# Weight copies of an eight-core transformer kernel moved behind the x loads and into the FFN steps

## The chip, the cores and the metric

The kernel runs on 8 cores of one Trainium2 chip, each core on one batch element of 2048 tokens by 1024 features, with no traffic between cores. The metric is the device time in microseconds of the slowest core.

## The reference

```python
x = L0_attn_a_X                                   # (8, 2048, 1024), float32
x = x + dense_attention(_layernorm(x))            # causal, one head of 1024
x = x + ffn(_layernorm(x))                        # two layers, see below
x = x + top32_attention(_layernorm(x))            # causal, 16 heads of 64
x = x + ffn(_layernorm(x))                        # the same two layers, same weights

def _layer(x, wqkv, qs, ksc, wo, lg, lb, w1, b1, w2, b2):   # called for 2 layers
    q, k, v = split(shift_token(x) @ wqkv)        # 1024 x 1536
    q, k = rotary_xpos(l2norm(q) * qs, l2norm(k) * ksc)
    x = x + local_attention(q, k, v) @ wo         # window 512; 512 x 1024
    h = layernorm(shift_token(x)) * lg + lb
    a, g = split(h @ w1 + b1)                     # 1024 x 5460
    return x + (a * gelu(g)) @ w2 + b2            # 2730 x 1024
```

The names of the two attentions and of ffn are shortened here.

## The kernel before

The program has a short start (constants, rotary tables), then four stages with a barrier of all engines after each part: `attention_a` (`ln_project`, then `dense_attention`), `ffn`, `attention_b`, `ffn`. Activations are feature-major, 128 features by 512 tokens to a tile, four blocks of 512 tokens. `ln_project` loads one block of x at a time (2 MB, one buffer `xf`); the load of block b+1 waits until block b has been normalized out of `xf`. The FFN weights come as float32 and are needed as bf16: DMAs of the GpSimd queue, from DRAM to DRAM, write bf16 copies (`c_wqkv`, `c_wo`, `c_w1`, `c_w2`) once, and both FFN stages read the copies; their semaphores (`cv_...`) are waited for ahead of the first load of each. The FFN runs eight steps (layer 0 blocks 0 to 3, layer 1 blocks 0 to 3), and step i's MLP is woven with step i+1's attention on each engine. The w1 chunks (four buffers) and w2 pieces (two) are loaded by the same GpSimd queue, each as soon as its buffer is free; SyncE loads `f`, the block of x, into one of two buffers, and issues transposes, wq loads and stores.

Of the kernel before, what the change touches and what calls it, by code (L numbers as in the profile page):

```python
# [17 lines left out]
NCH = 8  # L18
# [7 lines left out]
NH1 = 22  # L26
# [432 lines left out]
def ln_project(K, kind, x_src, sink):  # L459


    nc, sem, cT, dr = K.nc, K.sem, K.c, K.dr
    st = contextlib.ExitStack()
    BL = 512
# [25 lines left out]
    def pool():  # L490
        g = nc.gpsimd
        for i, x in enumerate("qkv"):
            g.dma_start(w[i][:], dr[kind + "W" + x + "T"].rearrange(
                "(c p) e -> p c e", p=128)).then_inc(wld[i].h, 16)
        if kind == "a":
            convert_weights(K)

    def sp_load(b):
        s = nc.sync
# [541 lines left out]
    st.close()  # L1041


def convert_weights(K):

    g, dr = K.nc.gpsimd, K.dr
    for li in range(2):
        for nm in ("wqkv", "wo"):
            done = K.sem["cv_%s%d" % (nm, li)]
            g.dma_start(dr["c_" + nm][li], dr["f_" + nm][li]).then_inc(done.h, 16)  # L1050
        for c in range(NH1):
            done = K.sem["cv_w1%s%d" % ("a" if c < 11 else "b", li)]
            g.dma_start(dr["c_w1"][li, c], dr["f_w1"][li, c]).then_inc(done.h, 16)
        for e in range(NCH):
            done = K.sem["cv_w2%d" % li]
            g.dma_start(dr["c_w2"][li, e], dr["f_w2"][li, e]).then_inc(done.h, 16)


def rotary_tables(K):
# [66 lines left out]
            at += 1  # L1126


def ffn(K, x_src, x_dst):

# [2 lines left out]
    BL = 512  # L1135
    NS = 8
# [234 lines left out]
    def act_attn(i):  # L1371
        s = nc.scalar
        b = block[i]
        if layer[i] == 0:
            s.wait_ge(fld[i % 2].h, fld[i % 2].at(16 * (i // 2 + 1)))
            if i:
                s.wait_ge(qmm.h, qmm.at(12 * i))
            for q in range(4):
                act_cast(i, 2 * i, q, False)
                yield  # L1380
            act_rstd(2 * i)
            yield
        s.wait_ge(halo.h, halo.at(4 * i + 2))
        if layer[i] == 0:
            s.wait_ge(nstat.h, nstat.at(8 * i + 4))
        else:
            s.wait_ge(nstat.h, nstat.at(4 * mid[i]))
        for k in range(2):
            s.activation(hs[:, 4 * k:4 * k + 4, :], f[i % 2][:, 4 * k:4 * k + 4, 1 - k:1 - k + BL],  # L1389
                         AF.Identity).then_inc(hsc.h, 1)  # L1390
        yield
        for r in range(12):
            p, tc = r // 4, r % 4
            s.wait_ge(qmm.h, qmm.at(12 * i + r + 1))
            if p == 2:
                if tc == 0 and i:
                    s.wait_ge(sav.h, sav.at(sims[i]))
                s.activation(Vt[b % 2][:, tc, :], psA[:, r % 4, :],
                             AF.Identity).then_inc(vev.h, 1)
                yield  # L1400
                continue
            j = 8 * i + r
            if j >= 2:
                s.wait_ge(rot.h, rot.at(6 * (j - 2) + 1))
            s.activation(sq[j % 2][:], psA[:, r % 4, :], AF.Square).then_inc(qsq.h, 1)
            s.wait_ge(rot.h, rot.at(6 * j + 1))
            s.activation(n2[j % 2][:], n2[j % 2][:], AF.Ln,
                         bias=cT["eps30"][:]).then_inc(qln.h, 1)
            s.wait_ge(qln.h, qln.at(2 * j + 1))
            s.activation(n2[j % 2][:], n2[j % 2][:], AF.Exp, scale=-0.5).then_inc(qln.h, 1)  # L1410
            yield
        n = len(tiles[i])
        for hp in range(4):
            for k in range(n):
                j = sims[i] + hp * n + k
                _, _, s0, s1, _ = tiles[i][k]
                s.wait_ge(smm.h, smm.at(j + 1))
                if j >= 4:
                    s.wait_ge(sav.h, sav.at(j - 3))
                s.activation(P[j % 4][:, :, s0:s1],  # L1420
                             psA[:, 2 * (j % 2):2 * (j % 2) + 2, s0:s1],
                             AF.Exp).then_inc(sex.h, 1)
                yield
            u = 4 * i + hp
            s.wait_ge(sav.h, sav.at(sims[i] + (hp + 1) * n))
            if u:
                s.wait_ge(son.h, son.at(u))
            s.activation(rz[:], psZ[:], AF.Ln).then_inc(srz.h, 1)
            s.wait_ge(srz.h, srz.at(2 * u + 1))
            s.activation(rz[:], rz[:], AF.Exp, scale=-1.0).then_inc(srz.h, 1)  # L1430
            yield
        for e in range(NCH):
            yield
        s.wait_ge(halo.h, halo.at(4 * i + 4))
        s.wait_ge(qmm.h, qmm.at(12 * (i + 1)))
        yield
        m = mid[i]
        for q in range(4):
            act_cast(i, m, q, True)
            yield  # L1440
        act_rstd(m)
        yield
        if i:
            s.wait_ge(bmm.h, bmm.at(2 * NH1 * i))
        for q in range(4):
            s.wait_ge(lap.h, lap.at(8 * i + 2 * q + 2))
            for c in range(2):
                e = 2 * q + c
                s.activation(h2[:, e, :], lt[q % 2][:, c, :], AF.Identity,  # L1449
                             scale=lng[:, layer[i], e:e + 1],  # L1450
                             bias=lnb[:, layer[i], e:e + 1]).then_inc(lh2.h, 1)
            yield
# [76 lines left out]
    def dve_attn(i):  # L1529
        v = nc.vector  # L1530
        ft = f[i % 2]
        if layer[i] == 0:
# [13 lines left out]
                            ALU.mult).then_inc(f0.h, 1)  # L1546
            v.wait_ge(f0.h, f0.at(2 * i + 2))
            yield
        v.wait_ge(fld[i % 2].h, fld[i % 2].at(16 * (i // 2 + 1)))
        if i:  # L1550
            v.wait_ge(halo.h, halo.at(4 * i))
        dve_halo(i, cin)
# [76 lines left out]

    def sp_fload(i):
        s = nc.sync
        b = block[i]
        cols = slice(b * BL, (b + 1) * BL)
        if i >= 2:
            s.wait_ge(bo1.h, bo1.at(8 * (i - 1)))
        if layer[i] == 1:
            for k in range(2):
                s.wait_ge(sst[k].h, sst[k].at(64 * (i - 3)))  # L1640
        src = x_src if layer[i] == 0 else dr["f_C"]
        s.dma_start(f[i % 2][:, :, 1:BL + 1],
                    src[:, cols].rearrange("(c p) t -> p c t", p=128)
                    ).then_inc(fld[i % 2].h, 16)

    def sp_wload(g):
# [46 lines left out]
    def sp_mlp(i):  # L1693
        s = nc.sync
        li = layer[i]
        cols = slice(block[i] * BL, (block[i] + 1) * BL)
        for k in range(22):
            yield
        for e in range(NCH):
            k = NCH * i + e  # L1700
            rows = slice(e * 128, (e + 1) * 128)
            if li == 1:
                kx = NCH * (i - 4) + e
                if kx >= 2:
                    s.wait_ge(bo2.h, bo2.at(kx - 1))
                s.dma_start(xr[e % 2][:], x_src[rows, cols]).then_inc(xld[e % 2].h, 16)
            yield
            if li == 1:
                s.wait_ge(bo2.h, bo2.at(kx + 1))
            else:  # L1710
                s.wait_ge(bo1.h, bo1.at(k + 1))
            dst = dr["f_C"] if li == 0 else x_dst
            s.dma_start(dst[rows, cols], ro[e % 2][:]).then_inc(sst[k % 2].h, 16)
            if e == NCH - 1 and i + 2 < NS:
                sp_fload(i + 2)
            yield


# [22 lines left out]
    def pool():  # L1741
        for c in range(4):
            pool_w1(0, c)
        for e in range(2):
            pool_w2(0, e)
        for i in range(NS):
            for c in range(4, NH1):
                pool_w1(i, c)
            if i + 1 < NS:
                for c in range(4):  # L1750
                    pool_w1(i + 1, c)
            for e in range(2, NCH):
                pool_w2(i, e)
            if i + 1 < NS:
                for e in range(2):
                    pool_w2(i + 1, e)
# [8 lines left out]

    def sp():
        s = nc.sync
        sp_fload(0)
        for li in range(2):
            for dst, src in ((lng, "f_lng"), (lnb, "f_lnb"), (b2, "f_b2")):  # L1770
                s.dma_start(dst[:, li, :], dr[src][li].rearrange("(a p) -> p a", p=128),
                            allow_slow_non_contiguous=True).then_inc(bld.h, 16)
            s.dma_start(b1[:, li, :], dr["f_b1"][li]).then_inc(bld.h, 16)
        sp_wload(0)
        sp_wload(1)
        sp_fload(1)
        both(sp_attn, sp_mlp)
        for k in range(2):
            s.wait_ge(sst[k].h, sst[k].at(16 * 4 * NS))
# [15 lines left out]
                 (bo1, 8 * NS), (bo2, 32)):  # L1795
        x.n += k
    for k in range(2):
        fld[k].n += 64
        wql[k].n += 192
        rtr[k].n += 64 * NS  # L1800
        w2l[k].n += 64 * NS
# [23 lines left out]
def build_program():  # L1825
# [40 lines left out]
        build_tables(K)  # L1866
        rotary_tables(K)
    attention_a(K, dr["x_fm"], x_A)
    ffn(K, x_A, x_B)
    attention_b(K, x_B, x_A)  # L1870
    ffn(K, x_A, x_out)
    es.close()
    return nc

# [76 lines left out]
```

## Time and profile before

| what | us or share |
| --- | --- |
| median of 3 runs (lowest to highest) | 7200.85 (7199.21 to 7281.65) |
| the profiled execution: its time | 7228.6 |
| its span on the slowest core (core 3) | 7227.1 |
| spans of the eight cores | 7132.2 to 7227.1 |
| PE / DVE / ACT / POOL busy, share of the span | 56% / 50% / 33% / 23% |
| mean DMA rate | 93 GB/s |
| first matmul of `ln_project` / of `dense_attention` | at 77.9 / 598.9 |

Times are from the profile of core 3. A share is busy time over the whole span and averages stages with different limits; the DMA share of a stretch is the mean busy share of the core's 16 DMA engines, and may come out a little over 1. GB/s counts the bytes moved in the stretch.

### The profile page before, as it was taken

What the parts mean: (1) busy time and instruction counts of PE and PEld (TensorE: products, weight loads), DVE (VectorE), ACT (ScalarE), POOL (GpSimd) and SP (SyncE); (2) the same over time, 40 slices, a digit from 0 to 9 for tenths busy, and PEclk for the clock granted to TensorE, in tenths of its full rate; (3) what the DMA queues carried; (4) which work ended last, traced back from release to release, by engine and by line L of the source; (5) the groups of instructions that cost most, each with busy time, mean ns of one, the idle gap of its engine ahead of it and who ended that gap; (6) DMA issues with size and microseconds to landing.
All of it is one profiled execution on the core that took longest, in us unless ns stands there. A gap on an engine that the chain in (4) does not pass through costs nothing. (4 is left out here: it accounts for less than half of the span.)

```text
span 7227.1 us, 65414 instructions; the slowest of 8 cores (7132.2 to 7227.1 us)
## 1 busy us (share of the span) xinstructions
PE 4032.5 (56%) x19216; PEld 1655.7 (23%) x19216; DVE 3646.4 (50%) x4621; ACT 2370.8 (33%) x3328; POOL 1684.2 (23%) x1129
## 2 busy tenths in 40 slices
PE   1237468778888897412212111121036887888888
PEld 0113223333333333100000000000012333333333
DVE  2002242333322322699999999999923322332323
ACT  1112144443434423233233222232224444343441
POOL 2000000000000000256656666666510000000000
PEclk7668779888999998655555555555567998899989
DMA  7982423334443345212222222222132333443334
GB/s 125 116 107 59 124 72 117 88 116 124 135 131 107 117 141 140 64 38 55 50 49 53 55 42 49 48 54 49 36 119 64 107 101 102 134 139 119 109 114 147
DMA packets 593690, 672.02 MB, mean 93 GB/s; under 512 B 428032, under 2 KB 442368, under 8 KB 584960
## 3 DMA queue, kind: packets, MB, share of 16 engines
q0 software_dynamic: 79472, 334.66, 19.1%
q1 hardware_dynamic: 513872, 333.17, 17.7%
q8 instruction: 165, 2.70, 0.2%
q14 instruction: 181, 1.48, 0.1%
HBM read 565.87 MB, written 110.10 MB: 94 GB/s over the span
## 5 line engine op out<-in xcount | busy, mean ns | idle before, releaser
L1333 PE MATMUL f_pb<-f_h,f_w 128*128 128x512 bf16 x5632 | 1377.5, 403 | 105.5 <-ACT f_h L1449 40.1
L764 PE MATMUL b_ps<-b_K,b_Q 64*128 64x512 bf16 (+3 forms) x640 | 139.1, 503 | 1566.2 <-ACT b_S L840 1358.3
L916 DVE MAX8 b_top<-b_R 128x8 f32<-128x384 f32 (+15 forms) x768 | 955.4, 1290 | 0.3
L943 POOL TENSOR_SCALAR b_keep<-b_S,b_top 128x384 bf16<-128x384 f32 (+15 forms) x256 | 772.4, 3017 | 638.3 <-DVE b_top L916 577.9
L1610 DVE SCALAR_TENSOR_TENSOR f_ag<-f_pb,f_b,f_gt 128x512 bf16<-128x512 f32 x352 | 261.1, 750 | 1272.6 <-PE f_pb L1333 1272.5
L1729 POOL DMA_DIRECT2D f_w<-c_w x352 | 186.1, 529 | 2603.4 <-PE f_pb L1333 2525.5
L1333 PEld LDWEIGHTS f_pb<-f_h,f_w 128*128 128x128 bf16 x5632 | 562.0, 103 | 880.5 <-issue 359.9
L1345 PE MATMUL f_pb<-f_ag,f_w 128*128 128x512 bf16 x2816 | 676.0, 395 | 24.9 <-DMA f_w<-c_w 20.8
L909 DVE MATCH_REPLACE8 b_R<-b_top,b_R 128x128 f32<-128x128 f32 (+15 forms) x512 | 651.8, 1286 | 0.0
L946 POOL TENSOR_TENSOR b_P<-b_P,b_keep 128x384 bf16<-128x384 bf16 (+15 forms) x256 | 574.2, 2243 | 38.9 <-POOL b_keep L943 1.3
L1283 PE MATMUL f_pa<-f_wq,f_hs 128*128 128x512 bf16 x1536 | 393.4, 414 | 226.6 <-ACT f_hs L1389 155.7
L840 ACT ACTIVATE b_S<-b_ps 128x1024 f32<-128x1024 f32 (+7 forms) x384 | 286.7, 770 | 689.4 <-POOL b_P L946 556.0
L1420 ACT ACTIVATE f_P<-f_pa 128x1024 bf16<-128x1024 f32 x448 | 304.9, 702 | 469.0 <-PE f_pa L1234 462.3
L764 PEld LDWEIGHTS b_ps<-b_K,b_Q 64*128 64x128 bf16 x640 | 27.4, 102 | 1649.8 <-issue 1648.7
L1345 PEld LDWEIGHTS f_pb<-f_ag,f_w 128*128 128x128 bf16 x2816 | 279.0, 101 | 396.5 <-issue 137.3
L904 DVE MAX8 b_top<-b_S 128x8 f32<-128x384 f32 (+15 forms) x256 | 317.7, 1287 | 66.7 <-POOL b_P L946 49.6
L788 PE MATMUL b_o<-b_PT,b_V 128*64 128x512 bf16 (+3 forms) x640 | 153.9, 465 | 334.1 <-DMA b_PT<-b_P 334.1
L1462 ACT ACTIVATE f_gt<-f_pb,f_b 128x512 f32<-128x512 f32 x352 | 230.2, 685 | 317.0 <-PE f_pb L1333 313.9
L909 DVE MATCH_REPLACE8 b_R<-b_top,b_S 128x384 f32<-128x384 f32 (+15 forms) x256 | 325.9, 1285 | 0.0
L1619 DVE SCALAR_TENSOR_TENSOR f_ro<-f_pb,f_b,f_f 128x512 f32<-128x512 f32 x128 | 95.9, 749 | 412.1 <-PE f_pb L1345 412.1
L1739 POOL DMA_DIRECT2D f_w<-c_w x128 | 67.6, 529 | 986.3 <-PE f_pb L1345 964.4
L857 ACT ACTIVATE b_P<-b_S,b_nm 128x384 bf16<-128x384 f32 (+15 forms) x256 | 293.7, 1194 | 5.4 <-ACT b_nm L850 1.5
(175 smaller groups left out, 5128.3 us busy)
## 6 DMA issues: line engine op xcount, KB each, us to landing
f_w<-c_w POOLq DMA_DIRECT2D x352, 512.0 KB, 4.0
f_w<-c_w POOLq DMA_DIRECT2D x128, 704.0 KB, 5.3
f_wq<-c_wqkv SPq DMA_DIRECT2D x48, 1024.0 KB, 6.5
c_w<-f_w POOLq DMA_DIRECT2D x44, 512.0 KB, 236.0
f_f<-x_A SPq DMA_DIRECT2D x8, 2048.0 KB, 15.1
f_C<-f_ro SPq DMA_DIRECT2D x64, 256.0 KB, 5.2
f_f<-f_C SPq DMA_DIRECT2D x8, 2048.0 KB, 16.1
f_xr<-x_A SPq DMA_DIRECT2D x64, 256.0 KB, 4.8
```

What stands on the lines that cost most here:

```text
L840: s.activation(S[g % 3][h][:, a0:a1], ps_s[h][:, 0:a1 - a0], AF.Identity).then_inc(sev.h, 1)
L857: s.activation(P[p][h][:, 0:W], S[g % 3][h][:, 0:W], AF.Exp, bias=nmax[p][h][:], scale=iscale).then_inc(sexp.h, 1)
L904: v.max(out=L[p][h][:, 0:8], in_=S[g % 3][h][:, 0:W]).then_inc(ssel.h, 1)
L909: v.match_replace(out=R[p][h][:, 0:W], in_to_replace=L[p][h][:, 8 * r - 8:8 * r], in_values=(S[g % 3] if r == 1 else R[p])[h][:, 0:W], imm ...
L916: v.max(out=L[p][h][:, 8 * r:8 * r + 8], in_=R[p][h][:, 0:W]).then_inc(ssel.h, 1)
L943: q.tensor_scalar(keep[:, 0:W], S[g % 3][h][:, 0:W], L[p][h][:, 31:32], None, ALU.is_ge).then_inc(skp.h, 1)
L946: q.tensor_tensor(P[p][h][:, 0:W], P[p][h][:, 0:W], keep[:, 0:W], ALU.mult).then_inc(smk.h, 1)
L1283: done = t.matmul(psA[:, r % 4, :], hs[:, c, tc * 128:(tc + 1) * 128], wq[g % 2][:, c, :], start=(c == 0), stop=(c == NCH - 1))
L1333: done = t.matmul(psB[c % 2][:], w1[k % 4][:, sh, dc, :], h2[:, dc, :], start=(dc == 0), stop=(dc == NCH - 1))
L1345: done = t.matmul(psB[e % 2][:], w2[k % 2][:, c, :], ag[:, c, :], start=(c == 0), stop=(c == NH1 - 1))
L1420: s.activation(P[j % 4][:, :, s0:s1], psA[:, 2 * (j % 2):2 * (j % 2) + 2, s0:s1], AF.Exp).then_inc(sex.h, 1)
L1610: v.scalar_tensor_tensor(ag[:, c, :], psB[c % 2][:], b1[:, li, c:c + 1], gt[c % 2][:], ALU.add, ALU.mult).then_inc(bag.h, 1)
```

## The change

`convert_weights` copied both layers' weights from inside the first `ln_project`, right behind the loads of its own weights. `convert_piece(K, li, k)` now issues one of a layer's 32 copies (0: wqkv, 1: wo, 2 to 23: w1 chunks, 24 to 31: w2 pieces). The 32 of layer 0 are issued in the first `ln_project` once all four x blocks have landed. The 32 of layer 1 are issued in the first FFN call, one behind the load of each even w1 chunk from 4 to 20, nine to a step, in steps 0 to 3. Apart from that, a block of `f` is loaded by four DMAs of 0.5 MB (two of the eight feature chunks each) instead of one of 2 MB, and each part is issued when the chunks that it overwrites have been read, behind every second store of the step two before.

```diff
--- before.py
+++ after.py
@@ -493,7 +493,9 @@
             g.dma_start(w[i][:], dr[kind + "W" + x + "T"].rearrange(
                 "(c p) e -> p c e", p=128)).then_inc(wld[i].h, 16)
         if kind == "a":
-            convert_weights(K)
+            g.wait_ge(xld.h, xld.at(64))
+            for k in range(32):
+                convert_piece(K, 0, k)
 
     def sp_load(b):
         s = nc.sync
@@ -1041,19 +1043,23 @@
     st.close()
 
 
-def convert_weights(K):
+def convert_piece(K, li, k):
 
     g, dr = K.nc.gpsimd, K.dr
-    for li in range(2):
-        for nm in ("wqkv", "wo"):
-            done = K.sem["cv_%s%d" % (nm, li)]
-            g.dma_start(dr["c_" + nm][li], dr["f_" + nm][li]).then_inc(done.h, 16)
-        for c in range(NH1):
-            done = K.sem["cv_w1%s%d" % ("a" if c < 11 else "b", li)]
-            g.dma_start(dr["c_w1"][li, c], dr["f_w1"][li, c]).then_inc(done.h, 16)
-        for e in range(NCH):
-            done = K.sem["cv_w2%d" % li]
-            g.dma_start(dr["c_w2"][li, e], dr["f_w2"][li, e]).then_inc(done.h, 16)
+    if k == 0:
+        done = K.sem["cv_wqkv%d" % li]
+        g.dma_start(dr["c_wqkv"][li], dr["f_wqkv"][li]).then_inc(done.h, 16)
+    elif k == 1:
+        done = K.sem["cv_wo%d" % li]
+        g.dma_start(dr["c_wo"][li], dr["f_wo"][li]).then_inc(done.h, 16)
+    elif k < 2 + NH1:
+        c = k - 2
+        done = K.sem["cv_w1%s%d" % ("a" if c < 11 else "b", li)]
+        g.dma_start(dr["c_w1"][li, c], dr["f_w1"][li, c]).then_inc(done.h, 16)
+    else:
+        e = k - 2 - NH1
+        done = K.sem["cv_w2%d" % li]
+        g.dma_start(dr["c_w2"][li, e], dr["f_w2"][li, e]).then_inc(done.h, 16)
 
 
 def rotary_tables(K):
@@ -1126,7 +1132,7 @@
             at += 1
 
 
-def ffn(K, x_src, x_dst):
+def ffn(K, x_src, x_dst, convert):
 
 
 
@@ -1372,7 +1378,7 @@
         s = nc.scalar
         b = block[i]
         if layer[i] == 0:
-            s.wait_ge(fld[i % 2].h, fld[i % 2].at(16 * (i // 2 + 1)))
+            s.wait_ge(fld[i % 2].h, fld[i % 2].at(64 * (i // 2 + 1)))
             if i:
                 s.wait_ge(qmm.h, qmm.at(12 * i))
             for q in range(4):
@@ -1546,7 +1552,7 @@
                             ALU.mult).then_inc(f0.h, 1)
             v.wait_ge(f0.h, f0.at(2 * i + 2))
             yield
-        v.wait_ge(fld[i % 2].h, fld[i % 2].at(16 * (i // 2 + 1)))
+        v.wait_ge(fld[i % 2].h, fld[i % 2].at(64 * (i // 2 + 1)))
         if i:
             v.wait_ge(halo.h, halo.at(4 * i))
         dve_halo(i, cin)
@@ -1629,18 +1635,18 @@
 
 
 
-    def sp_fload(i):
+    def sp_fload(i, q):
         s = nc.sync
         b = block[i]
         cols = slice(b * BL, (b + 1) * BL)
         if i >= 2:
-            s.wait_ge(bo1.h, bo1.at(8 * (i - 1)))
-        if layer[i] == 1:
+            s.wait_ge(bo1.h, bo1.at(8 * (i - 2) + 2 * q + 2))
+        if layer[i] == 1 and q == 0:
             for k in range(2):
                 s.wait_ge(sst[k].h, sst[k].at(64 * (i - 3)))
         src = x_src if layer[i] == 0 else dr["f_C"]
-        s.dma_start(f[i % 2][:, :, 1:BL + 1],
-                    src[:, cols].rearrange("(c p) t -> p c t", p=128)
+        s.dma_start(f[i % 2][:, 2 * q:2 * q + 2, 1:BL + 1],
+                    src[256 * q:256 * (q + 1), cols].rearrange("(c p) t -> p c t", p=128)
                     ).then_inc(fld[i % 2].h, 16)
 
     def sp_wload(g):
@@ -1711,8 +1717,8 @@
                 s.wait_ge(bo1.h, bo1.at(k + 1))
             dst = dr["f_C"] if li == 0 else x_dst
             s.dma_start(dst[rows, cols], ro[e % 2][:]).then_inc(sst[k % 2].h, 16)
-            if e == NCH - 1 and i + 2 < NS:
-                sp_fload(i + 2)
+            if e % 2 and i + 2 < NS:
+                sp_fload(i + 2, e // 2)
             yield
 
 
@@ -1746,6 +1752,9 @@
         for i in range(NS):
             for c in range(4, NH1):
                 pool_w1(i, c)
+                k = 9 * i + c // 2 - 2
+                if convert and c % 2 == 0 and k < 32:
+                    convert_piece(K, 1, k)
             if i + 1 < NS:
                 for c in range(4):
                     pool_w1(i + 1, c)
@@ -1765,7 +1774,8 @@
 
     def sp():
         s = nc.sync
-        sp_fload(0)
+        for q in range(4):
+            sp_fload(0, q)
         for li in range(2):
             for dst, src in ((lng, "f_lng"), (lnb, "f_lnb"), (b2, "f_b2")):
                 s.dma_start(dst[:, li, :], dr[src][li].rearrange("(a p) -> p a", p=128),
@@ -1773,7 +1783,8 @@
             s.dma_start(b1[:, li, :], dr["f_b1"][li]).then_inc(bld.h, 16)
         sp_wload(0)
         sp_wload(1)
-        sp_fload(1)
+        for q in range(4):
+            sp_fload(1, q)
         both(sp_attn, sp_mlp)
         for k in range(2):
             s.wait_ge(sst[k].h, sst[k].at(16 * 4 * NS))
@@ -1795,7 +1806,7 @@
                  (bo1, 8 * NS), (bo2, 32)):
         x.n += k
     for k in range(2):
-        fld[k].n += 64
+        fld[k].n += 256
         wql[k].n += 192
         rtr[k].n += 64 * NS
         w2l[k].n += 64 * NS
@@ -1866,9 +1877,9 @@
         build_tables(K)
         rotary_tables(K)
     attention_a(K, dr["x_fm"], x_A)
-    ffn(K, x_A, x_B)
+    ffn(K, x_A, x_B, True)
     attention_b(K, x_B, x_A)
-    ffn(K, x_A, x_out)
+    ffn(K, x_A, x_out, False)
     es.close()
     return nc
```

## Rows read from the trace of the kernel before

**Rows 1.** Timeline, TensorE, first projection: start, us, group, idle before and its releaser.

```profile
223.96 1.01 PE L585 MATMUL lp_s<-lp_xb,ones_sq 128*128 128x512 bf16 x2 [107.60 <-ACT lp_xb L538]
...
432.52 1.01 PE L585 MATMUL lp_s<-lp_xb,ones_sq 128*128 128x512 bf16 x2 [159.71 <-ACT lp_xb L538]
...
525.06 1.01 PE L585 MATMUL lp_s<-lp_xb,ones_sq 128*128 128x512 bf16 x2 [43.80 <-ACT lp_xb L538]
```

**Rows 2.** DMA view, 0 to 600 us: busy tenths in 40 slices; issues, KB, us to landing.

```profile
DMA  1007799999999999999999999999999999600000
...
c_w<-f_w POOLq DMA_DIRECT2D x44, 512.0 KB, 236.0
...
lp_x<-x_fm SPq DMA_DIRECT2D x4, 2048.0 KB, 95.0
...
lp_wv<-aWvT POOLq DMA_DIRECT2D x1, 2048.0 KB, 53.8
```

**Rows 3.** Windows, first FFN: stretch, busy us by engine, granted clock, DMA share, GB/s.

```profile
1300.00:1500.00 200.00, 165.39 (x815) 67.38 (x813) 50.92 (x73) 82.67 (x112) 13.63 (x26) 0.92 0.40 119
1500.00:1700.00 200.00, 163.76 (x752) 63.79 (x751) 60.86 (x88) 76.51 (x107) 11.62 (x22) 0.80 0.28 84
```

## The prediction

> The change acts first on the projection of the first stage. There TensorE is held up by x loads that share the DMA engines with the weight copies: it idles 107.6, 159.7 and 43.8 us ahead of the statistics of blocks 1, 2 and 3 [rows 1], 311 us in all. The wv load lands at about 107 us and the engines stay full until about 520 us, so the copies of both layers take about 410 us, one layer about 205, and a 2 MB x load in their midst takes 95 us in the median [rows 2].
>
> With the copies behind the last x load these gaps nearly close, and the projection ends at about 285 us instead of 598. The copies of layer 0 then start at about 170 us and run to about 375, that is, 90 us into the dense attention. Its row loads, stores and transposes share the engines with them; I price this as 65 us of those 90 lost. First stage: 311 - 65 = 246 us gained.
>
> Layer 1's 205 us of copies move into the first four FFN steps, where the DMA engines are busy at 0.28 to 0.40 [rows 3], so there is room, about 0.6 afterwards. But they stand in the same queue as the w1 loads. A w1 piece holds it for about 5 us once in two chunks, and four buffers cover that; the wqkv piece, 9 of a layer's 61 MB read and written, holds it about 30 us, which three loaded chunks cover only half. With slower transposes and wq loads I take 45 us lost. The four-part load of f gives about nothing. Sum: 7200 - 246 + 45 = 7000 us.
>
> The strongest way to the other side: every copy in the FFN stops TensorE for all of its 205 us, the dense attention stands still for 90, and small transfers in the FFN slow down for another 60 or so, which makes 7245 us.
>
> I predict 7000 us, range 6930 to 7075, with chances of 0.84 for faster by over 2%, 0.14 for within 2%, and 0.02 for slower.

## The result and the profile after

The changed kernel takes 7004.59 us (median of four runs, 6999.6 to 7121.37), the kernel before 7241.25 us in the same set (7199.21 to 7333.88). The ratio is 0.9726, with a 95% interval of 0.9698 to 0.9754: faster by 2.7%, or 197 us of 7200. The two medians differ by more, 237 us, because runs in which one die had a lower clock stand in them; ratios leave these runs out, here and below, and where cores are left out of a mean it is for the same reason.

The head of the profile page: first TensorE's line of before, then of after, slowest core (core 2), the span and the tenths in 40 slices of 175 us.

```profile
PE   1237468778888897412212111121036887888888
```

```profile
span 7004.6 us, 65499 instructions; the slowest of 8 cores (6957.9 to 7004.6 us)
...
PE   4644587788888878122112111111036887888888
...
PEclk9867788899999989555555555555567999999999
DMA  4854344445344363122222212222142333443334
```

TensorE's busy tenths in the first slices are now 4, 6, 4, 4 where before had 1, 2, 3, 7. To see where the time went, I took the moments at which TensorE was let out of the barrier behind each part, on every core of both profiled executions, and averaged the parts over the eight cores:

| part, mean of 8 cores, us | before | after | after - before |
| --- | --- | --- | --- |
| start and first projection | 598.8 | 403.0 | -195.8 |
| dense attention | 234.4 | 238.6 | +4.2 |
| first FFN | 1876.2 | 1905.2 | +29.0 |
| second projection | 230.0 | 228.2 | -1.8 |
| top-32 attention | 2361.2 | 2359.6 | -1.6 |
| second FFN | 1871.7 | 1849.6 | -22.1 |

The differences add up to -188 us. All that is gained in the first stage is gained by the end of the projection.

Timeline of TensorE in the first projection after, to be laid beside [rows 1]: start, us, group, idle before and its releaser.

```profile
123.30 1.01 PE L587 MATMUL lp_s<-lp_xb,ones_sq 128*128 128x512 bf16 x2 [5.24 <-ACT lp_xb L540]
...
172.78 0.59 PE L587 MATMUL lp_s<-lp_xb,ones_sq 128*128 128x512 bf16 x2
...
219.74 0.59 PE L587 MATMUL lp_s<-lp_xb,ones_sq 128*128 128x512 bf16 x2
...
406.61 1.01 PE L294 MATMUL a_S<-a_K,a_Q 128*128 128x128 bf16 x8 [115.56 <-PEq L703]
```

The statistics of blocks 1, 2 and 3 now start at 123.30, 172.78 and 219.74 us; of the gaps of 107.60, 159.71 and 43.80 us one of 5.24 us is left. The last matmul of the projection ends at 291 us. Then TensorE does nothing for 115.56 us and starts the dense attention at 406.61 us (before: 598.9).

DMA view of after, 0 to 600 us, to be laid beside [rows 2]: busy tenths in 40 slices of 15 us; issues, KB each, us to landing.

```profile
DMA  1007799900300499999999999980443344443354
...
c_w<-f_w POOLq DMA_DIRECT2D x22, 512.0 KB, 91.4
lp_x<-x_fm SPq DMA_DIRECT2D x4, 2048.0 KB, 12.9
```

A 2 MB x load lands in 12.9 us instead of 95.0. The engines are nearly idle from about 120 to 210 us, except for the x loads, and full from 210 to 406 us, which is the time of layer 0's copies: about 197 us.

What holds all engines from 291 to 406 us is seen at the line of the barrier behind the projection (L703): queue and operation, count, duration in ns, start.

```profile
L703 POOLq DRAIN  x1: 184614/184614/184614, 221.7 to 221.7; - x1
L703 ACTq DRAIN  x1: 699/699/699, 277.4 to 277.4; - x1
L703 PEldq DRAIN  x1: 4075/4075/4075, 287.0 to 287.0; - x1
L703 DVEq DRAIN  x1: 698/698/698, 291.2 to 291.2; - x1
L703 SPq EVENT_SEMAPHORE  x1: 17/17/17, 406.5 to 406.5; - x1
```

ScalarE, TensorE and VectorE reach the barrier at 277.4, 287.0 and 291.2 us. GpSimd reached it first of all, at 221.7 us, while the last of the 32 copies were issued, and its drain then took 184,614 ns, to 406.3 us; the last copy had landed at 405.3 us. No engine passes before it. The same drain in the kernel before:

```profile
L701 POOLq DRAIN  x1: 433473/433473/433473, 89.3 to 89.3; - x1
```

It ended at about 523 us, 2 us after the last copy had landed and 76 us ahead of the end of the projection, and so cost nothing that could be seen.

Windows of after, the last two lines to be laid beside [rows 3]: stretch, busy us of PE, PEld, DVE, ACT and POOL, granted clock, DMA share, GB/s.

```profile
200.00:291.00 91.00, 89.08 (x413) 40.03 (x410) 23.71 (x26) 30.80 (x42) 15.49 (x32) 1.00 0.96 122
...
300.00:400.00 100.00, 0.00 (x0) 0.00 (x0) 0.00 (x0) 0.00 (x0) 0.00 (x0) 0.50 0.98 109
...
1100.00:1300.00 200.00, 160.40 (x784) 65.12 (x782) 61.93 (x91) 85.35 (x117) 15.34 (x29) 0.89 0.38 112
1300.00:1500.00 200.00, 156.59 (x743) 63.94 (x741) 69.22 (x94) 86.89 (x118) 18.55 (x35) 0.89 0.50 133
```

From 200 to 291 us, while the copies already fill the DMA engines (0.96), TensorE is busy for 89.08 of 91 us: all the loads of the projection have landed by then. In the stretch from 300 to 400 us no engine computes and DMA is at 0.98. In the first FFN (it starts at 646 us) the DMA share with layer 1's copies is 0.38 and 0.50, where before it was 0.40 and 0.28; over the first 958 us of the stage, half of it, it is 0.46 instead of 0.36.

### The profile page after: what moved, and what is told of

Its sections match the earlier page's. It is cut to its first block and busy times, and to the rows that moved or that the text cites. A ratio compares the mean times of both kernels' runs of the same rounds, so it can differ in the third digit from the quotient of the medians.

```text
span 7004.6 us, 65499 instructions; the slowest of 8 cores (6957.9 to 7004.6 us)
## 1 busy us (share of the span) xinstructions
PE 3991.2 (57%) x19216; PEld 1650.4 (24%) x19216; DVE 3644.8 (52%) x4621; ACT 2369.2 (34%) x3328; POOL 1687.9 (24%) x1129
## 5 line engine op out<-in xcount | busy, mean ns | idle before, releaser
L1339 PE MATMUL f_pb<-f_h,f_w 128*128 128x512 bf16 x5632 | 1354.6, 399 | 114.5 <-ACT f_h L1455 41.9
```

The costliest lines, as they stand in the source:

```text
L1339: done = t.matmul(psB[c % 2][:], w1[k % 4][:, sh, dc, :], h2[:, dc, :], start=(dc == 0), stop=(dc == NCH - 1))
```

## The experiments

All ran against the kernel before, which took 7201.73 us (median of nine runs) in this set. Parts are again means over the cores of one profiled execution, from one barrier to the next.

### Both layers' copies behind the x loads, none in the FFN

```diff
             g.wait_ge(xld.h, xld.at(64))
-            for k in range(32):
-                convert_piece(K, 0, k)
+            for li in range(2):
+                for k in range(32):
+                    convert_piece(K, li, k)
...
-    ffn(K, x_A, x_B, True)
+    ffn(K, x_A, x_B, False)
```

> The changed kernel, but with the copies of both layers behind the four x loads of the first projection and none in the FFN. Theory A (the barrier behind the projection holds all engines until the last queued copy has landed, so that what counts is how many copies stand ahead of it): one layer's copies took 197 us from 209 to 406 us, two take to about 600 us, the dense attention starts at about 600 us as in the kernel before (599), the first FFN, free of copies, takes about 50 us less than the changed kernel's 1905, and the whole is about 7004 + 195 - 50 = 7150 us, 0.993 of the kernel before. Theory B (it is the order behind the x loads that brought the gain, and the copies may run on beneath the dense attention): the dense attention starts at about 290 to 400 us and the whole is at or below 7000 us.

The dense attention starts at 603.4 us in the mean, 599.9 on core 3: the whole gain of the first stage is gone. Waits of core 3 up to 610 us (engine, tile and line, releaser: us in total, times, longest), and the drains at its barrier:

```profile
PE a_S L294 <- PEq L704: 309.5, 1, 309.5
```

```profile
L704 POOLq DRAIN  x2: 49402/208010/366618, 233.0 to 2695.4; - x2
...
L704 DVEq DRAIN  x2: 698/700/703, 290.6 to 2914.7; - x2
```

VectorE is through at 290.6 us, as in the changed kernel, and TensorE then waits 309.5 us for the GpSimd drain, which lasts 366.6 us. The fastest of the four runs took 7178.66 us (the fastest of the kernel before in this set 7174.46), the median is 7292.64 us; there is no ratio, so that the whole is known less well than the parts. Against the 7150 us that theory A gave, the fastest run is 29 us longer. Theory B falls. The first FFN, now free of copies, takes 1867 us (cores 0 to 5), 38 us less than with them.

### Layer 0's copies without the wait for the x loads

```diff
         if kind == "a":
-            g.wait_ge(xld.h, xld.at(64))
             for k in range(32):
                 convert_piece(K, 0, k)
```

> The changed kernel without the wait of the copies for the x loads: layer 0's copies stand right behind the projection's own weight loads, as in the kernel before, layer 1's stay in the FFN. Theory A (the gain is the move of layer 1's copies, the wait for x adds little): copies run from 107 to about 310 us and hold up the loads of blocks 1 and 2, block 3's is free, the dense attention starts at about 425 us instead of 403 to 406, the whole is about 7025 us. Theory B (the order behind the x loads is the main part): the projection keeps gaps of about 100 us or more, the dense attention starts at 500 us or later, the whole is at 7100 us or more.

The ratio to before is 0.9814 (0.9767 to 0.9862); the median of four runs was 7128.42 us and the fastest 7047.82 us. The dense attention starts at 447 us in the mean of cores 0, 1, 6 and 7 (445.8 to 447.9), between the two theories, nearer A. On the other four it starts at 466.7 to 470.7 us; there the granted clock between 330 and 440 us was 0.80 to 0.82, where cores 0, 1, 6 and 7 had 1.00, so they are left out. Timeline of TensorE, core 0, the two groups that waited for x and the first group of the attention:

```profile
228.45 1.01 PE L586 MATMUL lp_s<-lp_xb,ones_sq 128*128 128x512 bf16 x2 [111.61 <-ACT lp_xb L539]
...
325.89 1.01 PE L586 MATMUL lp_s<-lp_xb,ones_sq 128*128 128x512 bf16 x2 [47.67 <-ACT lp_xb L539]
...
447.08 0.61 PE L294 MATMUL a_S<-a_K,a_Q 128*128 128x128 bf16 x8 [1.13 <-PEq L702]
```

Two gaps are back, 111.61 and 47.67 us; the third is gone, as the copies are through at about 322 us. So with layer 1 moved and the old order, the projection is 153 us shorter than before (600 to 447 on these cores), and the wait for x adds 44 us (447 to 403). The whole bears this out: the fastest runs, 7047.82 and 6999.6 us, are 48 us apart, the two ratios, 0.9814 and 0.9726, 0.0088 or 63 us.

### Layer 0's copies issued in the dense attention

```diff
# in ln_project
-        if kind == "a":
-            g.wait_ge(xld.h, xld.at(64))
-            for k in range(32):
-                convert_piece(K, 0, k)
# in dense_attention, pool()
         g = nc.gpsimd
+        for k in range(32):
+            convert_piece(K, 0, k)
         for qb in range(4):
```

> The changed kernel with layer 0's copies issued at the start of the dense attention instead of in the projection. Theory A (115 us idle at the barrier in the changed kernel are the wait for the copies, not contention): the dense attention starts at about 292 us. How much of that is kept measures the contention by itself: the copies then run beside it from 292 to about 490 us. If small transfers slow down as much as the x loads did in the kernel before (95 us against 12), the dense attention takes some 90 us longer, ends at about 617 instead of 642 us, and the whole is about 6980 us; if it hardly feels the copies, it ends at about 535 us and the whole is about 6900 us. Rival (the idle 115 us are not from the copies): the dense attention still starts at about 400 us.

The idle time at the barrier is gone, as theory A had it: the dense attention starts at 295.7 us in the mean, and at 290.3 on the six cores with a granted clock of 1.00 in the projection (0.82 on cores 6 and 7). But it then takes 426.3 us instead of 238.6, and projection and attention together end at 722 us instead of 641.6. The ratio to before is 0.9931 (0.9849 to 1.0013), against 0.9726 of the changed kernel. The fastest of the eight runs took 7107.18 us, 108 us more than that of the changed kernel; the two parts account for 80 us of it. The kernel is slower because hardly anything of the attention goes on beside the copies, while in the changed kernel the first 82 us of them (209 to 291) run beside the projection at no cost. SyncE's DMA issues of this kernel, core 0 (a group's us run from its first start to its last end):

```profile
293.49 157.92 SPq L408 DMA_TRANSPOSE a_PT<-a_Pm  x4
451.46 0.62 SPq L420 DMA_DIRECT2D a_xt<-x_fm  x1
492.07 0.34 SPq L422 DMA_DIRECT2D x_A<-a_rt  x1
```

And those of the changed kernel, core 2, where the copies are through:

```profile
411.42 8.78 SPq L408 DMA_TRANSPOSE a_PT<-a_Pm  x4
420.25 0.57 SPq L420 DMA_DIRECT2D a_xt<-x_fm  x1
```

Issuing the four transposes of the first 512 queries, each of which waits until the one before it has landed, takes 157.92 us beside the copies and 8.78 us without them. The times to landing of all sixteen transposes, first of this kernel, then of the changed one:

```profile
DMA to landing us min/median/max: 2.6/3.9/65.9
```

```profile
DMA to landing us min/median/max: 2.3/3.1/4.3
```

The store that follows the first row load comes 40.6 us after the load's issue (4.9 us in the changed kernel, 420.25 to 425.20). The DMA view of core 0 from 293 to 452 us gives packets, MB and share for the GpSimd queue with the copies (q0) and for the queue with the transposes (q1):

```profile
q0 software_dynamic: 976, 17.37, 99.4%
q1 hardware_dynamic: 864, 0.20, 0.8%
```

A packet of the copies has 17.8 KB in the mean, one of the other queue 0.23 KB, and the two queues moved nearly as many packets each. Windows of core 0, columns as above:

```profile
340.00:390.00 50.00, 0.00 (x0) 0.00 (x0) 0.35 (x1) 0.00 (x0) 0.00 (x0) 0.50 0.97 106
390.00:440.00 50.00, 0.00 (x0) 0.00 (x0) 0.00 (x0) 0.00 (x0) 0.00 (x0) 0.50 0.99 111
440.00:490.00 50.00, 0.74 (x2) 0.29 (x3) 0.00 (x0) 0.00 (x0) 0.00 (x0) 0.50 0.95 109
```

From 340 to 490 us TensorE is busy for 0.74 us in all. From the first store at 492 us to the end of the attention at 718.5 us it is 226 us, hardly less than the whole attention takes when alone (234 and 239 us in the means above).

### A block of f in one load

The diff puts `sp_fload` and its semaphore counts back to those of the kernel before; the copies stay where the change put them.

```diff
-            s.wait_ge(bo1.h, bo1.at(8 * (i - 2) + 2 * q + 2))
+            s.wait_ge(bo1.h, bo1.at(8 * (i - 1)))
...
-        s.dma_start(f[i % 2][:, 2 * q:2 * q + 2, 1:BL + 1],
-                    src[256 * q:256 * (q + 1), cols].rearrange("(c p) t -> p c t", p=128)
+        s.dma_start(f[i % 2][:, :, 1:BL + 1],
+                    src[:, cols].rearrange("(c p) t -> p c t", p=128)
...
-            if e % 2 and i + 2 < NS:
-                sp_fload(i + 2, e // 2)
+            if e == NCH - 1 and i + 2 < NS:
+                sp_fload(i + 2)
```

> The changed kernel with a block of f loaded by one DMA of 2 MB again, as in the kernel before. Theory A (the four-part load is what made the second FFN shorter, 1872 to 1850 us in the mean of the cores): the second FFN takes about 1872 us again, the first about 1925 instead of 1905, and the whole is about 45 us longer, 7050 us. Rival (the 22 us come from the clock or from scatter between executions): both FFNs keep their 1905 and 1850 us, and the whole stays at 7005 us.

The ratio to before is 0.9802 (0.9761 to 0.9844), 0.0076 or some 55 us above that of the changed kernel, though the intervals of the two, each against its own set of runs, nearly touch. The first FFN takes 1928.4 us (changed kernel: 1905.2), the second 1865.0 (1849.6). What waits for f, and the time of its loads, all of the execution; first before, core 3, then the changed kernel, core 3, then this one, core 0:

```profile
  DMA f_f<-f_C: 34.6, 8
...
DMA to landing us min/median/max: 12.8/15.8/20.9
```

```profile
DMA to landing us min/median/max: 3.8/6.1/15.4
```

```profile
  DMA f_f<-f_C: 25.7, 6
...
DMA to landing us min/median/max: 10.9/14.0/16.9
```

In the first and the last an engine sits idle for the f load at 8 and 6 places, 34.6 and 25.7 us in all (on cores 0 and 5 of the kernel before it was 13.9 and 17.4 us, on cores 3 and 5 of this one 15.2 and 17.9); in the changed kernel there is no such line, and a quarter lands in 6.1 us in the median, where the whole block took 14 to 16. Theory A holds for the direction. The size is less certain: with f in four parts the second FFN took 1849.6 us in the changed kernel and 1863.6 us (cores 0 to 3, 6 and 7) with both layers' copies in the projection, with f in one part 1871.7 and 1865.0 us.

## Why the prediction was right in the sum, and where its steps missed

The time was forecast as 7000 us and came to 7004.59. Two of the steps missed, in opposite directions and by nearly the same amount, so that the hit within 5 us is luck. That the time fell inside the range is not: with the load of f put back to one part, the second miss taken away, the kernel took 7056.95 us, still inside 6930 to 7075.

**The main cause of the measured gain** is that one layer's weight copies, 197 us of full DMA engines (forecast 205), no longer stand ahead of the dense attention: the first projection is 196 us shorter (598.8 to 403.0 us), and the rest of the kernel together changes by +8 us. With both layers' copies behind the x loads, the projection took 603.4 us, the dense attention started no earlier than before, and the fastest run was 7178.66 us, against 7174.46 of the kernel before. So the order behind the x loads gives nothing by itself. It is worth some 45 us only once the second layer's copies are away: without it the projection took 447 us instead of 403, and the fastest run of the whole kernel 7047.82 us instead of 6999.6.

**The gaps of TensorE close: right.** They were forecast to nearly close, and the projection to end at 285 us; of 311 us, 5 are left, and the last matmul ends at 291 us. An x load lands in 12.9 us instead of 95.

**The loss behind the projection: the step that failed.** The prediction had the copies run from 170 to 375 us, 90 us into the dense attention, which would lose 65 of these 90 us, so that the first stage gained 246 us. The stage gained 192 us. Three things were off. The copies started at 209 us, since they wait for the fourth x load, which was only issued at 198.4 us, when block 2 had been normalized out of the only buffer; they ended at 406 us. The attention did not run beside them at all: the barrier behind the projection contains a drain of GpSimd that lasted 184.6 us, until the copies had landed, and TensorE stood for 115.6 us. And without a barrier in the way it does hardly better: with the copies issued inside the attention, this started at 296 us, but from 340 to 490 us TensorE was busy for 0.74 us, and the two parts ended at 722 us instead of 642. The prediction assumed that the attention keeps a quarter of its pace beside the copies; it keeps almost none, as 199 us of copies made it 188 us longer. Of the 54 us that were missed, 25 are the longer overlap (115 instead of 90 us), 25 the assumed pace, and 4 a dense attention of 238.6 instead of 234.4 us.

The traces show where the time goes. Issuing four transposes takes 157.9 us beside the copies and 8.8 us alone, as each is waited for before the next is issued, and one takes up to 65.9 us to land instead of at most 4.3. Meanwhile the queue with the transposes moved 864 packets of 0.23 KB in the mean, and the queue with the copies 976 of 17.8 KB. The Trainium skill, DMA: Bandwidth & Descriptors, section Queues, rings and completion order, says that each DMA engine takes turns between the queue rows that have work, one whole packet at a time. That fits these numbers, nearly one packet to one and a transfer of many small packets being delayed the most; no run here shows the single turns. On the barrier, the Trainium skill, PSUM — Partial Sum Buffer, section Engine vs sequencer instructions, says that drain waits for the engine to go fully idle; by the 184.6 us here, this includes the DMAs that GpSimd has queued: in four kernels, with 32 or 64 copies outstanding, the drain ended within 2 us of the landing of the last of them.

**Layer 1's copies in the FFN: right in size, in mechanism only in part.** Forecast were 45 us lost, some 15 of them for one large piece and the rest for slower transposes and wq loads. With f in one load as before and the copies in the FFN, the first FFN took 1928.4 us, against 1876.2 us before: 52 us. With f in four parts it took 1905.2 us with copies and 1867 us without: 38 us. The large piece was to hold the queue for 30 us, half of it covered. Timeline of the changed kernel, core 2, GpSimd issues and TensorE in the first FFN step (start, us, group, idle before and releaser):

```profile
808.24 0.53 POOL L1735 DMA_DIRECT2D f_w<-c_w  x1 [158.38 <-PE f_pb L1339]
808.76 0.53 POOL L1051 DMA_DIRECT2D c_wqkv<-f_wqkv  x1
...
809.97 0.53 POOL L1735 DMA_DIRECT2D f_w<-c_w  x1 [0.68 <-PE f_pb L1339]
...
843.81 3.57 PE L1339 MATMUL f_pb<-f_h,f_w 128*128 128x512 bf16 x8 [25.75 <-DMA f_w<-c_w]
```

The w1 load issued at 809.97 us stands behind the wqkv copy issued at 808.76 us, and TensorE waits 25.75 us for it, until 843.81 us. The copy lands in 32.9 us. The w1 copies of 0.5 MB land in 6.1 us, and the other waits of TensorE for w1 in this stage are three of 7.3 us in all. Over the eight cores this one wait is 10.1 to 26.0 us, and in the mean TensorE's waits for w1 in this stage grew from 8.5 to 25.6 us. Slower transposes show too: VectorE waits 11.0 us for those of the queries, in the mean, and did not wait for them before. But TensorE's waits for wq loads, forecast to grow, fell from 17.3 to 7.9 us. How the rest of the 38 to 52 us comes about was not taken apart.

**The load of f in four parts "gives about nothing": wrong.** With it put back to one load the kernel took 7056.95 us (median; ratio 0.9802 instead of 0.9726), the first FFN 23 us and the second 15 us longer. No wait for f is among the longest of the kernel before, but they are spread over up to eight places, 34.6 us in all on core 3, 13.9 on core 0. By the parts the load in quarters is worth 39 us in the two FFNs together, by the ratios some 55, and other pairs of executions, with their scatter, give as little as 10; the waits for f that it removes are 14 to 35 us a core. So its direction is shown and its size is not. The two FFNs together came to 7 us more than before instead of the 45 forecast, 38 us less, and this made up for most of the first stage's missing 54 us; by the kernel with f in one load it is the load in quarters.

## What to carry to other kernels

Bulk copies that saturate the DMA engines cost nearly their whole time beside a stage with short transfers on its critical path (188 of 199 us in the dense attention); they cost little where the work runs from loads made ahead (TensorE busy for 89.08 of 91 us at a DMA share of 0.96 at the end of the projection). So the question is not how to order them ahead of a DMA-bound stage but how much of them can be moved into a stage with DMA room and prefetched operands, and in pieces shorter than the prefetch depth (the 0.5 MB pieces here, not the 3 MB one). Before counting on an overlap across a barrier, look at the drains of its line: a queue that still has DMAs under way may hold every engine, as GpSimd's did here for 115.6 us.

## What the runs showed of the hardware

- GpSimd's drain in the barrier lasts until its queued DRAM-to-DRAM copies have landed: 184.6 us for 32 copies, to 406.3 us with the last landing at 405.3; 366.6 us for 64, to 599.6 us with the last landing at 597.6.
- Beside saturating copies, issuing four DMA transposes in turn took 157.9 us instead of 8.8, a factor of 18; a 2 MB load took 95.0 us instead of 12.9, a factor of 7.
- In the idle stretch the granted clock is 0.50, the lower level (1.2 GHz), and the first matmul group of the dense attention takes 1.01 us instead of 0.61; the first three groups of the attention take 5.3 us instead of 2.8, the fourth is as before, so this costs 2.5 us and explains nothing of the result.
